# Attention masks laid by 64 x 64 products on two banks at once

## The diff under test

Each mask was laid by products of a 128 x 128 identity with 128 x 384 columns of constants (in `smax` as 128 + 256). It is now laid by products of 64 x 64 parts of the identity with 64 x 192 columns. For two banks, a round has four of them: the first 64 columns of each tile of one bank, from the upper 64 rows of the array, and the last 64 columns of each tile of the other bank, from the lower. A second round takes the other halves. TensorE waits on a new semaphore, `mask`, between the first and the second round of a pair. The constants are laid out anew to suit. A step had 8 + 4 mask products and has 16 + 16.

```diff
+PAIRS = ((2, 3), (1, 0))
...
-            mask_a = sa("mask_a", [P, HEADS, 2, P], F16)
-            mask_t = sa("mask_t", [P, P], F16)
+            mask_a = sa("mask_a", [P, HEADS, T, HALF], F16)
+            mask_t = sa("mask_t", [P, HALF], F16)
...
+            def mask_round(pair, source, first):
+
+                for half, g in enumerate(pair if first else pair[::-1]):
+                    r = slice(HALF * half, HALF * (half + 1))
+                    for f in range(2):
+                        o = ps[HALF * f:HALF * (f + 1), g, 0:N].rearrange("p (t w) -> p t w", t=T)[:, :, r]
+                        last = nc.tensor.matmul(o, ident_h[r, r], source(r, g, f), start=first, stop=False, skip_group_check=True)
+                return last
...
-                for at, g in enumerate(ORDER):
-                    need(pe, s["exp"], 8 * n + 2 * q - 1 + at // 2)
-                    nc.tensor.matmul(ps[:, g, 0:P], ident_h[:, :], mask_a[:, head_of(q, g), 0, :], start=True, stop=False, skip_group_check=True)
-                    nc.tensor.matmul(ps[:, g, P:N], ident_h[:, :],
-                                     mask_a[:, head_of(q, g), 1, :].rearrange("p (a w) -> p a w", a=1).to_broadcast([P, T - 1, P]),
-                                     start=False, stop=False, skip_group_check=True)
+
+                def source(r, g, f):
+                    m = mask_a[r, head_of(q, g)]
+                    return m if f == 0 else m[:, 1:2].to_broadcast([HALF, T, HALF])
+                for at, pair in enumerate(PAIRS):
+                    need(pe, s["exp"], 8 * n + 2 * q - 1 + at)
+                    mask_round(pair, source, True).then_inc(s["mask"], 1)
+                for at, pair in enumerate(PAIRS):
+                    pe.wait_ge(s["mask"], 16 * n + 4 * q + at + 1)
+                    mask_round(pair, source, False)
...
-            def masks(heads):
-
-                for g in heads:
-                    nc.tensor.matmul(ps[:, g, 0:N], ident_h[:, :], mask_t[:, :].rearrange("p (a w) -> p a w", a=1).to_broadcast([P, T, P]),
-                                     start=True, stop=False, skip_group_check=True)
-
             def masks_and_turn(n, q):
 
-                pe.wait_ge(s["mx"], 8 * n + 2 * q + 1)
-                masks((2, 3))
-                pe.wait_ge(s["mx"], 8 * n + 2 * q + 2)
-                masks((0, 1))
+                def source(r, g, f):
+                    return mask_t[r, :].rearrange("p (a w) -> p a w", a=1).to_broadcast([HALF, T, HALF])
+                for at, pair in enumerate(PAIRS):
+                    pe.wait_ge(s["mx"], 8 * n + 2 * q + 1 + at)
+                    mask_round(pair, source, True).then_inc(s["mask"], 1)
+                for at, pair in enumerate(PAIRS):
+                    pe.wait_ge(s["mask"], 16 * n + 4 * q + 2 + at + 1)
+                    mask_round(pair, source, False)
```

More of the change, by code:

```diff
@@ L245, in program @@
             "x_in", "txt_in", "gsum", "gsum0", "gray", "gray_hi", "gray_lo", "gray_z", "gray_st", "strip", "conv", "edge", "hp", "var1", "rst1", "xn1", "xT", "xTh", "xTl",
-            "qk", "q_bias", "q_rows", "vps", "vaug", "q_hi", "k_hi", "q_lo", "k_lo", "smax", "mx", "mxT", "av_half", "aug", "st", "exp", "av",
+            "qk", "q_bias", "q_rows", "vps", "vaug", "q_hi", "k_hi", "q_lo", "k_lo", "smax", "mask", "mx", "mxT", "av_half", "aug", "st", "exp", "av",
             "vz", "nwt1", "nwt2", "nws1", "nws2", "nmr1", "nmr2", "lnv1", "lnv2", "lnd", "rd", "aof", "aoh", "aol", "pj", "h1", "var2", "rst2", "xn2", "xT2", "x2h", "x2l",
@@ L1652, in shape_constants @@
     off = -30000.0
[L1654 to L1662, removed]
+    k = i[:, None] % HALF
+    c = HALF * (i[:, None] // HALF) + i[None, :HALF]
+    m = c - window
+    ok = (m <= k) & (k - m < window)
+    ok = np.stack([ok & (m >= 0), ok, ok], axis=1)
+    mask_a = np.where(ok[:, None], slopes[None, :, None, None] * (m - k)[:, None, None, :], off).astype(np.float16)
+    mask_t = np.where((k <= c) & (c - k < window), 0.0, off).astype(np.float16)
     def parts(v):
```

## The program it belongs to

```python
attn = jnp.einsum('bhnd,bhmd->bhnm', q, k) * SCALE
rel = pos[None, :] - pos[:, None]
attn = attn + slopes[:, None, None] * rel
attn = jnp.where(jnp.abs(rel) >= 64, -jnp.inf, attn)
attn = jnp.where(rel > 0, -jnp.inf, attn)
attn = softmax(attn, axis=-1)
out = jnp.einsum('bhnm,bhmd->bhnd', attn, v)
```

## Where the time went without the edit

| | |
|---|---|
| median of 3 runs | 1247.06 us (1244.61 to 1248.08) |
| profiled execution | 1251.71 us, span 1250.0 us |
| TensorE matmul busy | 1047.3 us, 84% |
| VectorE busy | 797.3 us, 64% |
| ScalarE busy | 624.1 us, 50% |
| GpSimd busy | 532.6 us, 43% |
| TensorE from 400 to 500 us | 87.25 us busy of 100, granted clock 1.00 |
| TensorE from 200 to 300 us | 79.78 us busy of 100, granted clock 0.90 |

### Its profile

One profiled execution on the slowest core, in us unless ns is written; L12 is line 12 of the kernel. 1 busy time (PEld: TensorE's weight loads), 2 busy tenths in 40 slices (PEclk: granted clock), 3 DMA queues, 4 the chain that ended last, 5 costly groups with the idle time before them and its releaser, 6 DMA issues.

```text
span 1250.0 us, 54169 instructions
## 1 busy us (share of the span) xinstructions
PE 1047.3 (84%) x21450; PEld 826.4 (66%) x21451; DVE 797.3 (64%) x1951; ACT 624.1 (50%) x1409; POOL 532.6 (43%) x604
## 2 busy tenths in 40 slices
PE   2688777887788889889876169999999999999997
PEld 2456555555556666656654059999999999866664
DVE  4435766666667777767764536666666666567776
ACT  2255434535544556555443046666666666554443
POOL 5636656755854444554233301111111111167675
PEclk9989988989999999999998579999999999999998
DMA  8734445443612334322211242222222222356664
GB/s 236 166 91 108 112 132 143 115 113 120 171 51 84 110 121 121 112 74 79 74 58 53 105 127 84 83 79 82 81 81 84 84 84 84 111 173 205 209 216 156
DMA packets 115624, 142.87 MB, mean 114 GB/s; under 512 B 11340, under 2 KB 94966, under 8 KB 115318
## 3 DMA queue, kind: packets, MB, share of 16 engines
q1 hardware_dynamic: 90230, 85.76, 22.5%
q0 software_dynamic: 25216, 54.46, 16.1%
HBM read 92.58 MB, written 52.47 MB: 116 GB/s over the span
## 4 chain that ended last, share of the span: by engine, by line
PE 58%; DVE 14%; issue 9%; ACT 8%; POOL 7%; DMA 2%; SPq 1%; DVEq 0%; ACTq 0%; POOLq 0%
PE ps L261 15%; PE ps L263 14%; PE ps L262 14%; DVE mx L1162 5%; PE ps L572 4%; PE ps L592 4%; ACT prob L889 3%; PE ps L545 3%; DVE q_l L1146 2%; PE ps L739 2%; ACT q_h L877 1%; POOL stage L1542 1%; POOL w_h L1543 1%; PE ps L492 1%; ACT hs L988 1%
## 5 line engine op out<-in xcount | busy, mean ns | idle before, releaser
L261 PE MATMUL ps<-xe_h,w_h 128*128 128x256 f16 (+1 forms) x672 | 184.2, 274 | 1.4 <-DVE xe_l L1401 1.0
L263 PE MATMUL ps<-xe_h,w_l 128*128 128x256 f16 (+1 forms) x672 | 183.8, 274 | 0.0
L262 PE MATMUL ps<-xe_l,w_h 128*128 128x256 f16 (+1 forms) x672 | 183.8, 274 | 0.0
L979 ACT ACTIVATE u<-ps,bias 128x256 f32<-128x256 f32 (+3 forms) x216 | 107.2, 496 | 142.7 <-PE ps L263 141.7
L1396 DVE TENSOR_TENSOR hT_l<-hs,hT_h 128x256 f16<-128x256 f32 (+3 forms) x216 | 98.0, 454 | 123.1 <-ACT hs L988 119.8
L1487 POOL TENSOR_TENSOR one_p<-zero 128x1 f32<-128x1 f32 x103 | 19.9, 193 | 340.4 <-DVE yo L1408 305.6
L261 PE MATMUL ps<-w_h,hT_h 128*128 (+3 forms) x480 | 132.0, 275 | 8.4 <-DVE hT_l L1396 8.1
L1389 DVE SCALAR_TENSOR_TENSOR prd<-ps,bias,u 128x256 f32<-128x256 f32 (+3 forms) x216 | 110.3, 511 | 41.3 <-ACT u L979 26.5
L263 PE MATMUL ps<-w_h,hT_l 128*128 (+3 forms) x480 | 131.4, 274 | 0.0
L262 PE MATMUL ps<-w_l,hT_h 128*128 (+3 forms) x480 | 131.2, 273 | 0.0
L1519 POOL TENSOR_TENSOR aoT_l<-aof,aoT_h 128x384 f16<-128x384 f32 x32 | 29.2, 911 | 232.3 <-ACT aoT_h L902 232.3
(11 more groups left out here) (224 smaller groups left out, 2856.7 us busy)
## 6 DMA issues: line engine op xcount, KB each, us to landing
xg<-xs_scratch SPq DMA_DIRECT2D x56, 256.0 KB, 3.0
ys_scratch<-yo POOLq DMA_DIRECT2D x56, 256.0 KB, 2.9
strip<-gray_scratch SPq DMA_DIRECT2D x96, 144.0 KB
xin<-in_x_dram SPq DMA_DIRECT2D x32, 384.0 KB, 5.0
h_scratch<-h SPq DMA_DIRECT2D x16, 384.0 KB, 2.5
x_scratch<-x SPq DMA_DIRECT2D x16, 384.0 KB, 3.5
x2c<-x_scratch SPq DMA_DIRECT2D x16, 384.0 KB, 3.5
h1c<-h_scratch SPq DMA_DIRECT2D x16, 384.0 KB, 3.1
```

Of the source, the lines that this page charges most:

```text
L261: nc.tensor.matmul(out_ap, lh, rh, start=start, stop=False)
L262: nc.tensor.matmul(out_ap, lh, rl, start=False, stop=False)
L263: return nc.tensor.matmul(out_ap, ll, rh, start=False, stop=stop)
L979: nc.scalar.activation(u3[0:m, o, 0:width], ps[0:m, 2 * o, 0:width], ACT.Identity, bias=bias).then_inc(s[nm + "u3"], 1)
```

## Measured

New time over old: 1.0236, so slower.

| | before | changed |
|---|---|---|
| median | 1247.57 us (4 runs, 1244.61 to 1260.73) | 1280.57 us (4 runs, 1269.60 to 1287.54) |
| span of the profiled execution | 1250.0 us | 1285.8 us |
| first to last maxima step (of 64) | 619.0 us | 655.6 us |
| of that at the lower clock (1.2 GHz) | 54.6 us | 109.5 us |

The medians are 33 us apart, and the ratio, estimated from the single times, is 1.0236 with a 95% interval of 1.0132 to 1.0340: slower. The 36.6 us that the attention phase grew are the whole growth of the profiled span (35.8 us).

What follows compares the result with a forecast made beforehand. The prediction took the attention phase (some 630 us, 64 steps) as bound by TensorE, the busiest engine, and each step's serial chain. Its terms, -12.8 + 3.8 + 3, net about -6 us, gave 1241 us, range 1231 to 1252.

Steps and rivals of the forecast that it cites:

- The masks of the maxima save 0.20 us a step: Attention phase, ahead of the banded maxima: four overlapping rounds end at 0.46 us, saving 0.20 us a step, 12.8 over 64.
- The score masks lose 0.06 us a step: Behind the second reduction: two masks took 0.33 us, the new order about 0.38; loses 0.06 us a step, 3.8 in all.
- The supply of instructions costs 3 us: In the scores: if instruction supply causes the 0.81 us stall, 20 more products and weight loads a step lengthen it, 3 us.
- The strongest way to the other side is 1255 us: TensorE's wait on its own result costs 0.15 us more in 128 places, instruction supply the rest; near 1255 us; slower 0.19.
- the net of -6 us: Whole kernel: -12.8 for maxima masks, +3.8 for score masks, +3 for instruction supply, about -6 us; chance of faster 0.56.

## Afterwards

### Why the prediction was wrong

It forecast 1241 us, in 1231 to 1252; the kernel took 1280.57 us, ratio 1.0236 (1.0132 to 1.0340): it moved the other way, out of the range. **The main cause is not in the mask products but in what they did to TensorE around them: later instructions and a lower clock.** In the attention phase of the profiled execution, pauses at boundaries of 256 instructions grew from 38.8 to 59.6 us, priced at 17 us, and the time at 1.2 GHz from 54.6 to 109.5 us, priced at 25 us, of a growth of 36.6 us. The prices are from a fit over eight executions. That added instructions alone cost time is shown by a run that added nothing else; the part of the clock rests on the fit and on runs that moved it together with other things.

- *The masks of the maxima save 0.20 us a step.* The sign was right, the size off: the way from the first mask to the next product went from 754 to 639 ns, 0.11 us. The forecast had four rounds start 0.08 us apart, the third at 0.30 us, when its wait ends, and the masks end at 0.46. The medians of the starts are 0, 0.11, 0.35 and 0.46 us: rounds stand 0.107 us apart, and the wait was 0.05 us longer. The forecast also left out what a change of tile shape costs. Behind the masks it is in both kernels and takes nothing from the saving: before, the last mask (256 columns, 107 ns of streaming) was followed by the next product after 202 ns, and after the change a last mask of 192 columns (80 ns) after 173 ns. But ahead of the masks it is new: behind a 128 x 128 product of 256 columns the first mask started after 109 ns, and starts after 203 ns now. With that the saving is near 3 us over the phase, and not 12.8. The Trainium skill's page "TensorEngine Tiling (Array Packing)", section "Key Properties", has it that a change of tiling mode drains the engine; the 93 to 95 ns beyond the columns agree.
- *The score masks lose 0.06 us a step.* They lost 0.22 us where the second reduction was waited for: from its end to the turn of the maxima passed 613 ns instead of 392. The same terms were short: the rounds, the wait, and a change of tile from 64 by 64 to 128 by 128 ahead of the turn, which the old masks didn't have. Over the phase a saving of some 3 us and a loss of some 10 us make the mask work some 7 us worse instead of 9 better, counted from the starts; the fit, whose error there is some 6 us, doesn't resolve it.
- *The supply of instructions costs 3 us.* The mechanism was named, and its size missed by far. With the old masks and 20 products of one column (and their weight loads) added to each step the kernel took 1272.79 us against 1250.07, with 7.6 us for the products themselves. The stall of 0.81 us that the forecast had seen in the scores stands at such a boundary, in a run of 288 small instructions, and 40 more instructions a step brought the sum of such pauses from 38.8 to 67.3 us in an execution of 1284.90 us.
- *The clock isn't in the sum at all.* It should have been: the table of before had 0.90 from 200 to 300 us. With the same rounds made of products of 64 by 128, only 4 mask products more a step than before, pauses were back at 40.0 us, but 95.7 us ran at the lower clock and the kernel took 1271.63 us. Two products of the full array that add zero, put into each step at the wait for the second reduction, brought the lower clock back to 54.6 us there, and the time to 1270.87 us. The same two products on the old masks gave 1267.89 us: the new rounds cost 3.0 us with them and 21.6 without. By the fit, 14 us of this closing are clock and 8 us are shorter boundary pauses.
- *The strongest way to the other side is 1255 us.* Its own terms don't come to that: 0.15 us in 128 places are 19 us, which on the net of -6 us make 1260 us. It named the wait and the supply, and not the clock, and was 26 us short (21 by its terms).

What stays open: whether the clock falls for the columns that no longer stream or for the waits between rounds, as the added full-array products removed both. Idle time alone it is not: with the old masks and 20 products more TensorE had no recorded product for 121.9 us of the phase, with the change for 119.3 us, and 64.8 and 109.5 us ran at the lower clock. Open is also the share of the loss that each part has in the timed runs, since the fit is of the profiled ones.

### What to carry to other kernels

Packing a product into quarters of TensorE's array saves columns, but it multiplies instructions: count them against a run of small products that already shows "issue" stalls (pauses for which the profile shows no cause), and look whether the stalls stand 256 recorded instructions apart. Here a round that had to wait for its predecessor started some 0.35 us behind it and each change of tile shape cost 0.09 us, also the one ahead of the packed products, so halving masks of 0.16 us had little to win. Where the granted clock of the stretch is below 1.00, streaming that is taken out can come back as time at half clock, so look at the clock by stretches before counting saved columns as saved time.

### What was not expected of the hardware

- The late blocks: pauses of 0.2 to 4.5 us at record numbers of one remainder modulo 256, in all eight profiled executions, ending a median 1.36 to 1.42 us after the landing of 16 KB.
- Two more products a step, in a kernel of some 540 recorded TensorE instructions a step, came with 12.6 us more of such pauses (38.8 to 51.4), as much as with the score masks in the new form, which are 12 products more (52.0 us). The count alone doesn't set the sum; what else does is not shown, with one profiled execution each.
- The granted clock can't be read off TensorE's busy share: from 100 to 200 us it was 0.93 at 78.07 us busy before, and 0.88 at 79.94 us busy after (products last longer at the lower clock).
